# Two attention layers with post-normalisation on one core: layer normalisations on GpSimd, steps spread over more units, the last batch taken by halves of its queries

### Which function is being tuned?

```python
# x: (4, 1024, 128), 4 batches of 1024 tokens of 128 features
def attn1(x):                         # 16 heads of 8 features
    Q, K, V = proj(Wq, bq), proj(Wk, bk), proj(Wv, bv)
    _, top_idx = top_k(norm(Q), 1024 // 5)          # 204 queries a head
    out_sel = softmax(take(Q, top_idx) @ K.T * 8 ** -0.5) @ V
    out = zeros.at[top_idx].set(out_sel)            # other rows are 0
    return out @ Wo.T + bo
def attn2(x):                         # 8 heads of 16 features, 4 segments of 256 tokens
    for e in range(4):                # segment e uses 128 >> e features
        xn = layernorm(x[:, e]) * norm_w + norm_b
        q, k, v = xn[..., :128 >> e] @ (q_w, k_w, v_w) + (q_b, k_b, v_b)
    a = softmax(q @ k.T * 128 ** -0.5) @ v          # all 1024 queries
    return segment_wise(a @ o_w + o_b) + x
x = layernorm(x + attn1(x))
x = layernorm(x + attn2(x))
```

### What does the change do?

For batches 1 to 3 the normalisations run whole on GpSimd: row sums by halving adds, mean, deviations, squares, again row sums, inverse deviation, scaling. For batch 0 VectorE does statistics and scaling with GpSimd's inverse deviation, and also the subtractions that split queries and keys into parts, which stay on GpSimd for the other batches. The steps between and behind the attentions stand in other slots: turning begins a unit later in "second" and the mixes, batch 3's turning and product move into the end of "mix1", and values of batch 2 move into "lead". The last batch takes the units of its first query half for all heads, then those of the second half, each with a load of its own; the first half's turning, product and normalisation stand in slots of the last stretch, the second half's behind the last unit, and each half is stored by itself. The attention output has two buffers in place of one. First-attention units between second-attention ones take key tiles in pairs, with the gather, guard and turning places of that unit changed to suit.

```diff
-             ("last", attention(L2, 3))]
+             ("last", attention(L2, 3)[0::2] + attention(L2, 3)[1::2])]
...
-               (2, 0, "at", 0, 0), (2, 1, "at", 1, 0), (2, 2, "y", 0, 0), (2, 3, "y", 1, 0), (3, 0, "norm1", 0, 0),
-               (3, 3, "norm2", 0, 0), (4, 0, "stats2", 0, 0), (4, 3, "norm3", 0, 0), (5, 0, "xt", 0, 0), (5, 1, "xt", 1, 0),
-               (5, 2, "q2", 0, 0), (5, 3, "q2", 1, 0), (6, 0, "k2", 0, 0), (6, 0, "q_first", 0, 0), (6, 1, "k2", 1, 0),
-               (6, 2, "k_first", 0, 0), (7, 0, "q_second", 0, 0), (7, 1, "v2", 0, 0), (7, 2, "k_second", 0, 0),
-               (7, 3, "v2", 1, 0), (9, 1, "v", 0, 3), (9, 3, "v", 1, 3)],
...
-    return [(1, 0, "at", 0, b), (1, 1, "at", 1, b), (2, 0, "y", 0, b), (2, 1, "y", 1, b), (3, 0, "norm1", 0, b),
-            (5, 0, "norm2", 0, b), (6, 0, "stats2", 0, b), (8, 0, "norm3", 0, b), (9, 0, "xt", 0, b), (9, 1, "xt", 1, b),
-            (10, 0, "q2", 0, b), (10, 1, "q2", 1, b), (11, 0, "q_first", 0, b), (11, 0, "k2", 0, b), (11, 1, "k2", 1, b),
-            (12, 0, "k_first", 0, b), (12, 1, "q_second", 0, b), (13, 0, "v2", 0, b), (13, 1, "k_second", 0, b),
-            (13, 1, "v2", 1, b)]
-
...
+    "second": [(3, 0, "at", 0, 0), (3, 1, "at", 1, 0), (3, 2, "y", 0, 0), (3, 3, "y", 1, 0), (3, 3, "stats1", 0, 0),
+               (4, 0, "stats1", 1, 0), (5, 0, "norm1", 0, 0), (5, 1, "stats2", 0, 0), (5, 2, "stats2", 1, 0), (6, 0, "norm2", 0, 0),
+               (6, 1, "xt", 0, 0), (6, 2, "xt", 1, 0), (6, 3, "q2", 0, 0), (7, 0, "q2", 1, 0), (7, 1, "k2", 0, 0),
+               (7, 1, "q_first", 0, 0), (7, 2, "q_rest", 0, 0), (7, 2, "k2", 1, 0), (7, 3, "q_second", 0, 0), (7, 3, "k_first", 0, 0),
+               (8, 0, "v2", 0, 0), (8, 0, "q_last", 0, 0), (8, 0, "k_rest", 0, 0), (8, 1, "k_second", 0, 0), (8, 1, "v2", 1, 0),
+               (8, 2, "k_last", 0, 0), (10, 1, "v", 0, 3), (10, 3, "v", 1, 3)],
+    "mix0": [(2, 0, "at", 0, 1), (2, 2, "at", 1, 1), (3, 0, "y", 0, 1), (3, 1, "y", 1, 1), (9, 0, "xt", 0, 1), (9, 1, "xt", 1, 1),
+             (10, 0, "q2", 0, 1), (10, 1, "q2", 1, 1), (11, 0, "k2", 0, 1), (11, 1, "q_first", 0, 1), (11, 2, "k2", 1, 1),
+             (12, 0, "v2", 0, 1), (12, 0, "k_first", 0, 1), (12, 1, "q_second", 0, 1), (13, 0, "v2", 1, 1),
+             (13, 1, "k_second", 0, 1)],
...
+             (13, 1, "k_second", 0, 2), (18, 0, "at", 0, 3), (18, 1, "at", 1, 3), (19, 0, "y", 0, 3), (19, 1, "y", 1, 3)],
+    "third": [(5, 0, "xt", 0, 3), (5, 1, "xt", 1, 3), (6, 0, "q2", 0, 3), (6, 1, "q2", 1, 3), (7, 0, "k2", 0, 3),
+              (7, 0, "q_first", 0, 3), (7, 1, "k2", 1, 3), (8, 0, "v2", 0, 3), (8, 0, "q_second", 0, 3), (8, 1, "k_first", 0, 3),
+              (8, 1, "v2", 1, 3), (9, 0, "ft", 0, 1), (9, 1, "k_second", 0, 3), (10, 0, "ft", 1, 1), (10, 1, "fo", 0, 1),
+              (11, 0, "fo", 1, 1)],
+    "last": [(4, 0, "ft", 0, 2), (4, 1, "ft", 1, 2), (5, 0, "fo", 0, 2), (6, 0, "fo", 1, 2), (11, 0, "ft", 0, 3), (13, 0, "fo", 0, 3)]}
...
-END_STEPS = [("ft", 0, B - 1), ("ft", 1, B - 1), ("fo", 0, B - 1), ("fo", 1, B - 1), ("norm4", 0, B - 1), ("norm5", 0, B - 1)]
+END_STEPS = [("ft", 1, B - 1), ("fo", 1, B - 1), ("stats3", 1, B - 1), ("norm3", 1, B - 1)]
...
+POOL_AT = {"second": [(5, "deviation", 0), (6, "deviation", 1)],
+           "mix0": [(1, "second_values", 0), (4, "norm1", 1), (5, "norm2", 1), (11, "q_rest", 1), (12, "k_rest", 1),
+                    (13, "q_last", 1), (14, "k_last", 1)],
+           "mix1": [(4, "norm1", 2), (5, "norm2", 2), (8, "norm3", 0), (11, "q_rest", 2), (12, "k_rest", 2),
+                    (13, "q_last", 2), (14, "k_last", 2)],
+           "third": [(0, "norm1", 3), (1, "norm2", 3), (7, "q_rest", 3), (8, "q_last", 3), (8, "k_rest", 3), (9, "k_last", 3),
+                     (11, "norm3", 1)],
+           "last": [(6, "norm3", 2), (13, "norm3", 3)]}
...
-    if unit.layer.one or unit.v % 2 == 0:
+    if unit.layer.one or unit.v % 2 == 0 or unit.b == B - 1:
...
+def is_mixed(u):
+
+    return UNITS[u].layer.one and u > START["mix0"]
...
+                    if len(LOADS[l]) == 2:
+                        sp.dma_start(queries[0:ROWS, s, :], heads16(q2_dram, b, v // 2)).then_inc(kv_in[s], 16)
+                    else:
+                        sp.dma_start(queries[0:ROWS, s, unit.q0:unit.q0 + L2.nq],
+                                     heads16(q2_dram, b, v // 2)[:, unit.q0:unit.q0 + L2.nq]).then_inc(kv_in[s], 16)
...
+            norm_steps = [0]
...
+            def row_sums(frm, to, n):
+
+                w = D // 2
+                next_to(pool.tensor_tensor(sums_p[:, 0:n, 0:w], frm[:, :, 0:w], frm[:, :, w:2 * w], ALU.add))
+                while w > 2:
+                    w //= 2
+                    next_to(pool.tensor_tensor(sums_p[:, 0:n, 0:w], sums_p[:, 0:n, 0:w], sums_p[:, 0:n, w:2 * w], ALU.add))
+                next_to(pool.tensor_tensor(to, sums_p[:, 0:n, 0], sums_p[:, 0:n, 1], ALU.add))
+                next_to(pool.tensor_tensor(to, to, share_t[:, 0:n], ALU.mult))
+
+            def normalise(frm, to, n, rdy):
+
+                mean, var, sq = mean_p[:, 0:n], var_p[:, 0:n], squares_p[:, 0:n, :]
+                row_sums(frm, mean, n)
+                next_to(pool.tensor_tensor(to, frm, mean.rearrange("p (t o) -> p t o", o=1).broadcast_to([P, n, D]), ALU.subtract))
+                next_to(pool.tensor_tensor(sq, to, to, ALU.mult))
+                row_sums(sq, var, n)
+                next_to(pool.tensor_tensor(var, var, eps_t[:, 0:n], ALU.add))
+                next_to(pool.tensor_tensor(var, var, power[:, 0:n], ALU.pow))
+                pool.tensor_tensor(to, to, var.rearrange("p (t o) -> p t o", o=1).broadcast_to([P, n, D]), ALU.mult).then_inc(rdy, 1)
+
+            def norm1(b):
+                pool.wait_ge(y_read, Y_NO["y", 1, b] + 1)
+                pool.wait_ge(x1_out, 16 * b)
+                normalise(zt[:, :, :], x1[:, :, :], TT, x1_rdy)
+
+            def norm2(b):
+                pool.wait_ge(x1_rdy, b + 1)
+                normalise(x1[:, :, :], xh[:, :, :], TT, xh_rdy)
+
+            def norm3(b):
+                n = TT // 2 if b == B - 1 else TT
+                pool.wait_ge(y_read, Y_NO["fo", 0 if b == B - 1 else 1, b] + 1)
+                normalise(fin_in[:, 0:n, :], y_sb[:, 0:n, :], n, y_rdy)
+
+            def deviation(no, t0=0):
+
+                var = var_p[:, t0:TT]
+                pool.wait_ge(sd_rdy, 2 * no + (2 if t0 == 0 else 1))
+                next_to(pool.tensor_tensor(var, mv[:, t0:TT, 1], eps_t[:, t0:TT], ALU.add))
+                pool.tensor_tensor(rstd[:, t0:TT], var, power[:, t0:TT], ALU.pow).then_inc(rt_rdy, 1)
+
+            todo = {"deviation": deviation, "second_values": second_values, "q_rest": q_rest_of, "q_last": q_last, "k_rest": k_rest_of,
+                    "k_last": k_last, "norm1": norm1, "norm2": norm2, "norm3": norm3}
...
-            def normalise(no, src, dst, rdy):
-
-                act.wait_ge(rt_rdy, no + 1)
-                for t in range(TT):
-                    ins = act.activation(dst[:, t, :], src[:, t, :], ACT.Identity, bias=shift[:, t:t + 1],
-                                         scale=rstd[:, t:t + 1])
-                ins.then_inc(rdy, 1)
...
+            def statistics(i, src):
+
+                for t in range(4 * i, 4 * i + 4):
...
+            def normalise(t0, t1, src, dst, rdy):
+
+                frm, to, n = src[:, t0:t1, :], dst[:, t0:t1, :], t1 - t0
+                own(dve.tensor_tensor(to, frm, mv[:, t0:t1, 0:1].broadcast_to([P, n, D]), ALU.subtract))
+                each = rstd[:, t0:t1].rearrange("p (t o) -> p t o", o=1).broadcast_to([P, n, D])
+                dve.tensor_tensor(to, to, each, ALU.mult).then_inc(rdy, 1)
...
+            def first_unit_in_pairs(u):
+                for k0 in range(0, TT, 2):
+                    pair = (k0, k0 + 1)
+                    for kt in pair:
+                        scores(u, kt)
+                    point(u, k0 // 2)
+                    for kt in pair:
+                        values_behind(u, kt)
+                    if k0 == 2:
+                        turn_guard(u + 1)
+                    if k0 == 4:
+                        turn_outputs(u - 1)
+                        for w in GATHERS.get(u, ()):
+                            gather(w)
+                    slot(u, k0 // 2)
...
             for u in range(N):
-                if UNITS[u].layer.one:
+                if is_mixed(u):
+                    first_unit_in_pairs(u)
+                elif UNITS[u].layer.one:
```

More of the change, by code:

```diff
@@ L155 @@
         STEPS.setdefault((START[stretch] + off, j), []).append((step_name, i, b))
[L158 to L166, removed]
@@ new lines @@
+DMAS_AT = {"second": [(1, "load_between", 0), (6, "store_x1", 0), (8, "store_q2", 0), (9, "store_k2", 0)],
+           "mix0": [(0, "load_between", 1), (9, "store_x1", 1), (14, "store_q2", 1), (16, "store_k2", 1)],
+           "mix1": [(0, "load_between", 2), (1, "store_attention", 0), (3, "load_finish", 0), (9, "store_x1", 2),
```

(130 more changed lines are left out.)

34 lines of the change are left out of this document (6 added, 28 removed), and 10 rows, old and new, of the table STEPS_AT.

### What did one profiled run look like?

How to read it: one execution, slowest core, us unless ns; L and a number is a source line. 1 busy time by engine, 2 the same in 40 slices (tenths; PEclk the granted TensorE clock), 3 DMA queues, 4 the chain that set the end, 5 groups by cost and what they waited for, 6 DMA issues and landing times.

```text
span 1029.0 us, 22505 instructions
## 1 busy us (share of the span) xinstructions
PE 813.6 (79%) x8548; PEld 382.5 (37%) x8548; DVE 711.1 (69%) x1762; ACT 563.3 (55%) x1197; POOL 377.9 (37%) x347
## 2 busy tenths in 40 slices
PE   6412777875798688889998788899887888999993
PEld 4201233332333234334443343444443434444442
DVE  7997666555435467767788677667767577888771
ACT  3400344433543354667666556776766686776782
POOL 4704477776767651443644312223001030000000
PEclk9755799987766888989999899999999999999996
DMA  7520112131122321121412321213232105121110
GB/s 254 209 102 2 39 40 58 40 81 39 21 60 82 105 63 41 41 62 42 152 54 57 88 82 41 73 32 133 75 98 70 43 22 186 43 92 35 52 35 22
DMA packets 63020, 73.68 MB, mean 72 GB/s; under 512 B 14513, under 2 KB 37568, under 8 KB 62912
## 3 DMA queue, kind: packets, MB, share of 16 engines
q1 hardware_dynamic: 54720, 71.20, 21.2%
q0 software_dynamic: 8192, 1.03, 2.1%
HBM read 29.81 MB, written 29.25 MB: 57 GB/s over the span
## 4 chain that ended last, share of the span: by engine, by line
PE 50%; DVE 19%; DMA 8%; ACT 7%; issue 6%; POOL 6%; SPq 4%; ACTq 0%; POOLq 0%; DVEq 0%
PE vbank L1215 14%; PE sbank L1204 13%; PE mbank L1188 12%; DVE mx_halves L1008 7%; DMA queries<-g_row 3%; POOL attention L653 3%; PE ybank L1149 3%; PE xbank L1228 2%; DMA att_in<-attention 2%; SPq L498 2%; DVE best_at L959 2%; ACT probs L728 2%; DVE best L958 2%; DVE stats L1040 2%; DVE left L961 2%
## 5 line engine op out<-in xcount | busy, mean ns | idle before, releaser
L1008 DVE TENSOR_REDUCE mx_halves<-mbank 128x1 f32<-128x512 f32 (+1 forms) x768 | 491.4, 684 | 175.7 <-PE mbank L1188 171.8
L728 ACT ACTIVATE probs<-sbank 128x512 f32<-128x512 f32 (+1 forms) x768 | 406.4, 565 | 208.4 <-PE sbank L1204 201.4
L1204 PE MATMUL sbank<-queries,keys 128*128 128x512 bf16 (+1 forms) x768 | 260.3, 390 | 37.5 <-ACT probs L728 19.3
L1215 PE MATMUL vbank<-probs,values 128*32 128x128 f32 (+1 forms) x6144 | 276.6, 285 | 5.5 <-ACT pv_sb L744 5.3
L1188 PE MATMUL mbank<-keys,queries 128*128 128x512 bf16 (+1 forms) x768 | 256.6, 414 | 22.7 <-DVE mx_halves L1008 15.1
L653 POOL DMA_INDIRECT attention<-o_sel,indices x128 | 139.4, 1089 | 241.1 <-DVE o_sel L1036 208.8
L1215 PEld LDWEIGHTS vbank<-probs,values 128*32 128x32 f32 x6144 | 141.1, 112 | 192.7 <-issue 140.8
L643 POOL DMA_INDIRECT q_sel<-q_tokens,indices x128 | 142.9, 1116 | 71.4 <-issue 37.7
L1188 PEld LDWEIGHTS mbank<-keys,queries 128*128 128x128 bf16 (+1 forms) x768 | 78.8, 114 | 110.7 <-DVE mx_halves L1008 33.4
L1204 PEld LDWEIGHTS sbank<-queries,keys 128*128 128x128 bf16 x768 | 68.4, 104 | 126.8 <-issue 43.9
L696 POOL TENSOR_TENSOR var<-mv,eps_t 128x8 f32<-128x8 f32 x12 | 2.5, 206 | 283.2 <-DVE mv L1043 283.1
(11 more groups left out here) (148 smaller groups left out, 632.6 us busy)
## 6 DMA issues: line engine op xcount, KB each, us to landing
keys<-k_parts SPq DMA_DIRECT2D x64, 192.0 KB, 2.7
k_parts<-k_part SPq DMA_DIRECT2D x36, 256.0 KB, 2.8
q_parts<-q_part SPq DMA_DIRECT2D x24, 256.0 KB, 2.8
queries<-q_parts SPq DMA_DIRECT2D x32, 192.0 KB, 3.3
values<-v_all SPq DMA_DIRECT2D x16, 256.0 KB, 3.0
values<-q_tokens_all SPq DMA_DIRECT2D x16, 256.0 KB, 3.2
k_parts<-q_part SPq DMA_DIRECT2D x12, 256.0 KB, 3.2
xT<-in_xT SPq DMA_DIRECT2D x4, 512.0 KB, 4.9
```

The costliest lines, as they stand in the source:

```text
L728: act.activation(probs[:, kt % RING, 0:L.nq], sbank[kt % 2][:, 0:L.nq], ACT.Exp, scale=L.scale).then_inc(exp_done, 1)
L1008: dve.tensor_reduce(mx2[0:w, u % 2, q, c:c + 1], mbank[h % M_BANKS][0:w, :], AX_X, ALU.max).then_inc(max_red, 1)
L1204: pe.matmul(sbank[kt % 2][:, 0:L.nq], keys[:, s, kt * P:kt * P + P], queries[:, s, q0:q0 + L.nq], start=True, stop=True).then_inc(score_mm, 1)
L1215: ins = pe.matmul(vbank[VW * g:VW * g + VW, 0:w], values[:, s, c:c + VW], probs[:, kt % RING, g * w:g * w + w], start=(kt == 0), stop=(kt ...
```

### What were the times without the change?

| | before |
|---|---|
| median of 3 runs | 1028.24 us (1025.65 to 1032.21) |
| the profiled execution's own time / its span | 1030.79 us / 1029.0 us |
| TensorE, busy | 813.6 us (79%) |
| VectorE, busy | 711.1 us (69%) |
| ScalarE, busy | 563.3 us (55%) |
| GpSimd, busy | 377.9 us (37%) |
| mean granted TensorE clock | 0.884 of full speed |

### What did the forecast say?

From about 110 us on TensorE was taken to bound the kernel, busy 79% of the span. 1028 us less 6 us in the tail and 24 us in the stretches gave about 998 us, range 976 to 1017 us.

### Did it help?

New time over old: 0.9386, so faster.

The changed kernel takes 967.53 us (median of 4 runs, 962.95 to 968.61) against 1030.22 us for the kernel before in the same comparison: a ratio of 0.9386, 95% interval 0.9336 to 0.9437, so 63 us less where 30 us were forecast. The profiled execution took 968.61 us, its span is 966.4 us. Medians and ratios leave out one run of the whole series, of 995.3 us with the turning a unit earlier, which fell in a slower state at a lower granted clock.

The account below looks back on a forecast made before the run.

Parts of the forecast that it names:

- the sum for the stretches: Second and mixed stretches onward: released TensorE waits of 37 us, two thirds expected to stay, 24 us gained.
- 14.9 us of waits for the load: TensorE's wait for the gathered output's load: turning a unit later lets it land, 14.9 us back.
- 5 us of smaller waits: Stretches: some 5 us of TensorE's smaller waits, added to the 37 us before the two thirds.
- The three waits that were to be halved: TensorE's waits of 14.1, 9.1 and 14.7 us in the stretches: half taken, say 17 us.
- the discount: Stretches: only two thirds of 37 us stay, 24 us, as one released wait exposes the next.
- The tail: Behind the last unit, 20.7 us: halved chain, scalings on VectorE and a smaller store give net about 6 us.
- The length of a normalisation on GpSimd: GpSimd: three full-width passes, two halving trees and small operations, some 14 to 16 us for each normalisation.
- the reading that batch 3 has just room for two of them: Before batch 3's next turning: two GpSimd normalisations in a row take about 32 us, as long as five units.
- The other side: GpSimd's long normalisations delay turning and gathered-query transfers, some 10 us in each of three batches: 1040 us; slower 0.05.

Follow-up runs that it names:

- four parts undone: The changed kernel with key tiles one at a time, one attention-output buffer, turning a unit earlier and last batch in old order: 1004.69 us, ratio 0.9782.

### Why was the forecast too small?

**What carried the result.** The largest cause is that the layer normalisations left the in-order streams of VectorE and ScalarE. With the statistics put back on VectorE and the scalings on ScalarE, all else as changed, the kernel took 996.4 us in place of 967.5 us: 29 of the 63 us. The reason is shown by the traces of these two kernels. ScalarE makes the exponentials and VectorE the row maxima that TensorE needs for its next matmuls; eight scalings, 3.2 us, or eight statistics with their aggregation, 2.2 us, in the middle of that stream hold TensorE up. With them back TensorE waits 17.7 us more for exponentials and 6.8 us more for maxima, and is busy 6.2 us longer.

**The second cause** is that turning the gathered output begins a unit later, so that the load has landed: undone, the kernel took 990.0 us, 22.5 us more by medians, and 12 us more in the profiled execution, where 12.4 us of waits for that load were back. How much of the 22.5 us is always there stays open. A second buffer for the attention output is worth 8.6 us (976.1 us without it, and 8.8 us of VectorE's waits for the store in that trace); key tiles in pairs and the last batch by halves some 4 us each (971.6 and 971.4 us without them), which is not clear of the noise.

These parts make some 68 us, more than the 63 us, so some are counted twice. And 13 us came in the stretch "second", of first-attention units alone, in which batch 0 is normalised, whichever part was undone (173.7 us before, 160.5 us after, 158.7 to 161.7 us with one or four parts undone). Gone there are waits of 5.2 us for exponentials and 4.9 us for rows that ScalarE scaled, which fits batch 0's scalings having left ScalarE; but no run put these back alone, and other steps of that stretch moved as well, so its cause is not shown.

**The step that failed is the sum for the stretches: it counted TensorE's waits and put a change of its busy time at nothing.** The forecast added 14.9 us of waits for the load, 17 us as half of the waits for exponentials, maxima and gathers, and 5 us of smaller waits, and kept two thirds of the 37 us, because one released wait exposes the next: 24 us. Outside the tail TensorE's idle time fell by 27.5 us (200.6 to 173.1 us), not far from that. But TensorE was also busy 28.8 us less for the same 8548 matmuls (813.6 to 784.9 us). That is nearly half of the gain and nearly all of what the forecast lacked, and it stood in no row that the forecast used. Where it came from:

- The clock. A row of waits has the idle time alone. Behind a wait of 2.4 us, with the scalings back, TensorE's granted clock was 0.54 for 3.7 us, and the same matmuls took 1.06 to 1.08 us in place of 0.59 to 0.65 us, so that this wait cost about 4 us. Over the whole execution TensorE's busy time at the lower of its two clock levels fell from 157.4 to 115.8 us. With some 0.42 of that time lost, as in those matmuls, this is an estimated 17 us of the 28.8 us. The largest share lies in the stretch "second", where TensorE's busy time fell from 134.2 to 122.9 us and its granted clock rose from 0.76 to 0.82; with the normalisations back it was still 0.83 there, so the clock did not rise by these alone. A lower clock does not follow every wait: one of 2.26 us in the changed kernel's third stretch left the clock at 1.00.
- Probably the key tiles in pairs. With one tile at a time TensorE was busy 785.8 us, hardly more than 784.9 us, but only 91.9 us of it at the lower level. Put at as much time at the lower level, by the same estimate, that would be some 11 us more, about what is left of the 28.8 us.

**That the idle time came out near 24 us was partly luck.** The load's 14.9 us went whole, as forecast. The three waits that were to be halved hardly moved as a sum, 82.8 to 82.4 us in the whole execution: those for exponentials fell from 19.3 to 5.8 us and those for maxima from 15.1 to 6.6 us, but TensorE's wait for gathered queries grew from 48.4 to 70.0 us. (Half of the three rows would have been 19 us, not 17.) The smaller waits gave 13.8 us and not 5 us: those for ScalarE's copies of queries, scaled rows and turned rows, 7.2, 4.9 and 1.7 us, are gone, while waits for loads of guard rows and query parts grew by 4.2 us. So a wait did grow in place of the released ones, as the discount had it: that for gathered queries. In the first mixed stretch, "mix0", it rose from 7.5 to 19.0 us, and that stretch gave back only 3.0 us; pairs of key tiles, which shorten an undisturbed unit from 9.38 to 7.82 us, were worth 4 us over twelve units and not 19. This wait does not come from the normalisations: with these back it was 67.0 us. What it does come from stays open.

**The second buffer was not priced.** That VectorE waited for the store of the batch before could be read in the chain of waits of the kernel before, at the start of the third stretch (start, us, what):

```profile
764.44 2.71 DMA attention<-att
...
767.24 0.22 DVE att L1032
```

**The tail was about right, term by term.** The forecast had 6 us net: 7 us for halving the chain and the store, 2 us for scalings on VectorE in place of ScalarE, less 3 us for the first half's steps inside the last stretch. The tail fell from 20.7 to 10.3 us. With the last batch in the old order, but scaled on VectorE, it was 19.1 us, so 8.8 us of this are the halves and 1.6 us the scalings; the last stretch is 3.4 us longer with halves. That is 7 us net. By the time of the whole kernel the halves alone were worth 4 us.

**The length of a normalisation on GpSimd, forecast as 14 to 16 us, was nearly right,** and so was the reading that batch 3 has just room for two of them. GpSimd in the changed kernel, start of third (first and last rows of each of the two):

```profile
725.96 1.26 POOL L710 TENSOR_TENSOR sums_pool<-x_tok 128x512 f32<-128x512 f32 x1 [45.82 <-DVE x_tok L1126]
...
740.49 1.90 POOL L726 TENSOR_TENSOR x<-x,variance_pool 128x1024 f32<-128x1024 f32 x1
742.47 1.27 POOL L710 TENSOR_TENSOR sums_pool<-x 128x512 f32<-128x512 f32 x1
...
756.97 1.90 POOL L726 TENSOR_TENSOR att_in<-att_in,variance_pool 128x1024 f32<-128x1024 f32 x1
```

Each takes 16.4 us (742.4 - 726.0, 758.9 - 742.5), and TensorE turns the result at 760.2 us, 1.4 us after it is there; no wait for it is left in the trace.

**The other side did not come.** GpSimd's long normalisations, holding up TensorE's turning, were the forecast's way to a slower kernel. GpSimd did disturb VectorE, as the last section shows: small VectorE operations took 23.1 us more in all, and 15.6 us of that went again with the normalisations off GpSimd. The 29 us are what the move gave net of this.

### What carries over to other kernels?

An operation in an engine that works in order costs what it delays behind it, not its share of busy time. Where one engine feeds the bounding one all the time, 2 to 3 us of other work in its stream are worth moving to an idle engine even at three times the length (here 16.4 us for 2.2 us of statistics and 3.2 us of scalings), if there is slack before the result is wanted. A sum of waits leaves out the bounding engine's own busy time: before trusting it, look at that engine's busy time stretch by stretch and at the granted clock behind its waits. A wait counts for more than its idle time where the clock falls behind it, as it did here behind a wait of 2.4 us and did not behind one of 2.3 us. And costs of parts that were undone one by one need not add up to the whole: here they came to more.

### What the hardware did that was not expected

Small VectorE operations became up to fourteen times longer while GpSimd worked on SBUF (the longest, a subtraction of gathered queries, took 2.82 us where 0.20 us is usual). VectorE, then GpSimd, of the changed kernel in mix0:

```profile
415.52 0.16 DVE L1051 TENSOR_REDUCE mx<-mx_halves 102x4 f32<-102x8 f32 x1
415.72 2.12 DVE L1052 TENSOR_SCALAR g_part<-mx 102x4 bf16<-102x4 f32 x1
```

```profile
415.40 1.10 POOL L650 DMA_INDIRECT q_sel<-q_tokens,indices  x1 [0.30 <-issue]
416.52 1.28 POOL L710 TENSOR_TENSOR sums_pool<-x 128x512 f32<-128x512 f32 x1
```

A tensor-scalar operation on four elements, 170 ns as a rule, took 2.12 us: it began during GpSimd's indirect transfer and ended at 417.84 us, just as GpSimd's 512-element add ended (417.80 us), so its time runs over the rest of one GpSimd instruction and the whole of the next. The reduction before it, 0.16 us in the middle of the indirect transfer, was not touched. Summed over the six small groups that make guard rows and query slots, VectorE's time rose from 64.9 us to 88.0 us; with the normalisations off GpSimd it was 72.4 us. It was not wholly new: in the kernel before, one such operation already took 1.30 us during a subtraction on GpSimd. The Trainium skill says in "SBUF — State Buffer", section "Who interferes with whom", that VectorE's tensor-scalar and cast operations in a two-port mode, and its operations with two SBUF inputs, share a port pair with GpSimd, and that whoever comes second waits for the whole instruction, while reductions never do; this trace agrees, with 2.12 us for 0.17 us and reductions at 0.16 us as before. Which mode these four-element operations ran in, no run here shows.
